# Cross attention: the sum over four heads moves from a VectorE reduction into four accumulating output products

**Profiler page.** How to read it: one execution, slowest core, us unless ns; L and a number is a source line. 1 busy time by engine, 2 the same in 40 slices (tenths; PEclk the granted TensorE clock), 3 DMA queues, 4 the chain that set the end, 5 groups by cost and what they waited for, 6 DMA issues and landing times. The chain is left out here.

```text
span 2157.6 us, 79866 instructions
## 1 busy us (share of the span) xinstructions
PE 1989.1 (92%) x26981; PEld 1475.4 (68%) x26982; DVE 1567.2 (73%) x5614; ACT 1263.4 (59%) x3636; POOL 1178.0 (55%) x1218
## 2 busy tenths in 40 slices
PE   8899999997999888869999999999789999989998
PEld 5577777774677667747777777777456666665897
DVE  7888888883777773558989898989667667654444
ACT  5555555554888523527777777777545555542332
POOL 3234344442888636637777777777266666634231
PEclk9999999997999979979999999999899999979999
DMA  7630000000000002311111111111220000000113
GB/s 229 205 126 0 0 0 0 0 1 1 1 0 0 1 19 63 91 72 39 38 37 37 37 37 37 37 37 59 102 83 0 0 0 0 0 2 31 39 48 99
DMA packets 48112, 86.63 MB, mean 40 GB/s; under 512 B 8608, under 2 KB 34208, under 8 KB 47392
## 3 DMA queue, kind: packets, MB, share of 16 engines
q1 hardware_dynamic: 42896, 74.84, 10.8%
q0 software_dynamic: 5120, 10.55, 1.5%
HBM read 72.73 MB, written 18.48 MB: 42 GB/s over the span
## 5 line engine op out<-in xcount | busy, mean ns | idle before, releaser
L2575 ACT ACTIVATE xat_scores<-xat_scores,xat_least 128x257 f32<-128x257 f32 x512 | 258.5, 505 | 84.3 <-DVE xat_least L2716 84.0
L2716 DVE CUSTOM_DVE_ANT_0 xat_scores<-bank,xat_mask_b 128x257 f32<-128x257 f32 x512 | 202.7, 419 | 51.4 <-PE bank L2421 45.3
L1109 POOL TENSOR_TENSOR gqa_rnorm<-gqa_norm_min,gqa_minus_half 128x12 f32<-128x12 f32 x64 | 145.8, 2278 | 104.7 <-DVE gqa_norm_min L1186 104.7
L2477 PE MATMUL bank<-ident,xat_scores 128*128 128x128 f32 x1024 | 189.7, 288 | 0.2 <-DVE xat_p_T L2723 0.2
L753 POOL TENSOR_TENSOR lin_q_softmax<-lin_q_exp,lin_q_rsum 128x512 f32<-128x512 f32 x64 | 66.7, 1042 | 223.4 <-DVE lin_q_rsum L814 223.4
L2477 PEld LDWEIGHTS bank<-ident,xat_scores 128*128 128x128 f32 x1024 | 116.2, 142 | 81.9 <-issue 43.8
L1427 POOL TENSOR_TENSOR bat_scores<-bat_scores,bat_max 128x512 f32<-128x512 f32 x128 | 130.4, 1040 | 32.6 <-DVE bat_max L1459 32.6
L1459 DVE CUSTOM_DVE_ANT_0 bat_scores<-bank,bat_causal_add 128x128 f32<-128x128 f32 x512 | 110.7, 286 | 47.2 <-PE bank L1315 47.2
L631 PEld LDWEIGHTS bank<-lin_w_v_out,lin_z_T 128*128 128x128 f32 x1024 | 119.1, 191 | 22.0 <-issue 20.2
L631 PE MATMUL bank<-lin_w_v_out,lin_z_T 128*128 128x128 f32 x1024 | 131.2, 281 | 1.3 <-ACT lin_z_T L683 1.3
L2621 POOL TENSOR_TENSOR xat_p_rsum_wide<-xat_p_rsum,xat_head_of_row 128x128 f32<-128x128 f32 x128 | 51.1, 400 | 146.2 <-DVE xat_p_rsum L2729 146.2
(11 more groups left out here) (361 smaller groups left out, 6019.9 us busy)
## 6 DMA issues: line engine op xcount, KB each, us to landing
glu_ctx_N<-in_ctxN SPq DMA_DIRECT2D x32, 576.0 KB, 3.7
xat_ctx_T<-in_ctxT SPq DMA_DIRECT2D x32, 516.0 KB, 3.5
xat_pad<-in_xat_pad SPq DMA_DIRECT2D x32, 128.5 KB, 3.3
expert_w<-in_glx_w SPq DMA_DIRECT2D x1, 4096.0 KB, 15.8
moe_rows<-in_moe_empty SPq DMA_DIRECT2D x1, 3120.0 KB, 15.4
moe_slot_row<-moe_rows SPq DMA_DIRECT2D x48, 65.0 KB, 1.9
slot_rows<-in_empty_rows SPq DMA_DIRECT2D x1, 2580.0 KB, 11.1
slt_rows<-slot_rows SPq DMA_DIRECT2D x40, 64.5 KB, 1.8
```

The costliest lines, as they stand in the source:

```text
L1109: pool.tensor_tensor(rn[h][:, :], sm[h][:, :], half_neg[:, :], ALU.pow).then_inc(rnorm, 1)
L2477: m = pe.transpose(dst[:, c * P:(c + 1) * P], sx[j % 2][:, g, c * P:(c + 1) * P], k.ident[:, :])
L2575: act.activation(sx[j % 2][:, g, :], sx[j % 2][:, g, :], ACT.Exp, bias=mn[j % 2][g][:, 0:1], scale=-1.0, accum_out=sm[j % 2][:, g:g + 1]). ...
L2716: dve.tensor_tensor_reduce(sx[j % 2][:, g, :], pS[g][:, 0:J], mb[slot][:, j, :], 1.0, BIG, ALU.add, ALU.min, mn[j % 2][g][:, 0:1]).then_in ...
```

**Starting point.**

| What | Value |
|---|---|
| Median of three runs | 2163.9 us |
| The profiled execution: its time, and its span | 2159.83 us, 2157.6 us |
| Busy over the span: PE, DVE, ACT, POOL | 92%, 73%, 59%, 55% |
| First and last start of the output product (64 matmuls) | 996.7 us, 1539.5 us |
| Busy from 1000 to 1500 us: PE, PEld, DVE, ACT, POOL | 492.25, 364.31, 450.83, 393.10, 362.66 us |
| Granted TensorE clock in that stretch | 1.00 of full speed |
| Output product, one matmul: least, median, largest | 275, 377, 579 ns |
| Head reduction on DVE, one of 128: least, median, largest | 339, 345, 376 ns |

**Reference program.**

```python
qh = (q @ Wq.T).reshape(B, Tq, H, hd).transpose(0, 2, 1, 3)
kh = (k @ Wk.T).reshape(B, Tk, H, hd).transpose(0, 2, 1, 3)
vh = (v @ Wv.T).reshape(B, Tk, H, hd).transpose(0, 2, 1, 3)
...
attn = jax.nn.softmax(scores, axis=-1)
out = jnp.einsum('bhqk,bhkd->bhqd', attn, vh)
out = out.transpose(0, 2, 1, 3).reshape(B, Tq, H * hd)
return out @ Wo.T
...
x = x + _L1_xattn_ref(...)
```

**Patch.**

`y` is now four products that accumulate in one bank, one for each head, with the same output weights. `o_mix` and `o_scale` write their unit to a buffer for the whole tile, 128 x (4 heads x 4 units x 32), so that the 128 columns of one head lie together. `o_sum` and its semaphore are gone.

```diff
-        om = [sb(f"o_mixed{i}", [P, QH, S]) for i in range(2)]
-        os_ = [sb(f"o{i}", [P, BT, S]) for i in range(2)]
+        om = [sb(f"o_of_heads{i}", [P, QH, BT, S]) for i in range(2)]
...
             def y(t, slot, at):
-                pe.wait_ge(o_kept, BT * t + BT)
+                pe.wait_ge(o_scaled, BT * t + BT)
                 dst = unit_bank(*at)
-                pe.matmul(dst[:, 0:P], os_[slot][:, :, :], wo[:, :], start=True, stop=True).then_inc(y_made, 1)
+                for h in range(QH):
+                    m = pe.matmul(dst[:, 0:P], om[slot][:, h, :, :], wo[:, :], start=(h == 0), stop=(h == QH - 1))
+                m.then_inc(y_made, 1)
...
-                wait(dve, o_kept, u - 1)
-                dve.scalar_tensor_tensor(out=om[j % 2][:, :, :], in0=va[j % 2][:, NC, :].rearrange("p (h q) -> p h q", q=S),
+                wait(dve, y_made, t - 1)
+                dve.scalar_tensor_tensor(out=om[slot][:, :, j, :], in0=va[j % 2][:, NC, :].rearrange("p (h q) -> p h q", q=S),
...
-                dve.tensor_tensor(om[j % 2][:, :, :], om[j % 2][:, :, :],
+                dve.tensor_tensor(om[slot][:, :, j, :], om[slot][:, :, j, :],
...
-            def o_sum(t, slot, j):
-                u = BT * t + j
-                dve.wait_ge(o_scaled, u + 1)
-                wait(dve, y_made, t - 1)
-                dve.tensor_reduce(os_[slot][:, j, :], om[j % 2][:, :, :].rearrange("p h q -> p q h"), AX,
-                                  ALU.add).then_inc(o_kept, 1)
...
-                    if more:
-                        o_sum(*two)
```

More of the change, by code:

```diff
@@ L2374, in stage_cross_attention @@
         t_made, pa_copied, pd_copied = sem("p_transposed"), sem("pT_copied_by_act"), sem("pT_copied_by_dve")
-        recip, no_made, o_kept = sem("recip_done"), sem("o_made"), sem("o_kept")
+        recip, no_made = sem("recip_done"), sem("o_made")
         o_mixed, vl_copied, p_spread, r_spread = sem("o_mixed"), sem("last_v_copied"), sem("last_p_spread"), sem("rsum_spread")
@@ L2811, in body @@
                     reciprocal(t, slot, 3)
-                    o_sum(t, slot, 2)
                     aggregate(dve, k, added, 2 * NT - 2, 0, NT - 1)
@@ L2815, in body @@
                     o_scale(t, slot, 3, (0, XX))
-                    o_sum(t, slot, 3)
                     add(t, (1, T1))
```

**Predicted.** Bound by a loop between DVE and TensorE: six added matmuls, 0.68 us less at most 0.1 hidden, times 32 tiles, add 19 to 22 us; removed reductions count nothing. Forecast 2184 us, between 2177 and 2189.

**After the run.** New time over old: 1.0086, so slower.

The changed kernel takes 2180.98 us (median of 4 runs, 2179.42 to 2182.08) against 2163.24 us for the kernel before in the same comparison (2160.33 to 2165.39): a ratio of 1.0086, with a 95% interval of 1.0073 to 1.0100. It is slower by 17.7 us.

What follows compares the result with a forecast made beforehand.

Steps and rivals of the forecast that it cites:

- The step that counted nothing for the removed reductions: DVE's tail of a slot: the 128 reductions, 345 ns each, some 44 us, lie almost wholly in slack; counted as nothing.
- 68 waits in 112 units: Sign of slack in DVE: from 1000 to 1500 us it waited 68 times for the scores, 38.5 us in all.
- The step that let DVE's strided writes cost what the old ones did: DVE's writes in the new layout: they should cost what the old ones did, so no time was added.
- The step that prices one added matmul at 0.11 us: Output product on TensorE: four matmuls take 0.61 us, one 0.27, so one more costs 0.11 and six cost 0.68 us.
- The step that multiplied by 32 tiles: Cross attention: 0.6 to 0.68 us added a tile, times 32 tiles, gives 19 to 22 us.
- nothing hid behind the last read: Output product beside DVE's last score read: at most 0.1 us of the added 0.68 us was to hide there.
- The loop of hand-overs: Between DVE and TensorE: next scores need the last bank read, the next read needs those scores; added products stand in it.
- The way to the other side: If DVE's list sets the pace: 33 us back against 21 paid, about 2152 us; faster by over 0.2%: 5%.

**Why the prediction was right, and where its sum was off.**

The prediction was 2184 us, between 2177 and 2189, and slower with a chance of 90%. The measured 2180.98 us lies in the range; the loss is 17.7 us, where 19 to 22 were summed. In what follows a slot is the time from the first score read of one unit to that of the next.

**The main cause.** The kernel became slower because three more products a tile stand in the one stretch of TensorE's list that the scores of the next unit wait for. With the reductions kept and only the products made four, the kernel took 2179.13 us against 2162.5, and the cross attention, from its first to its last score read, grew by 17.1 us, exactly as much as with the full change. In the trace of the changed kernel the product grew from 0.49 to 1.16 us, and the scores came 1.23 us after the last score read began instead of 0.56.

**The step that counted nothing for the removed reductions was right.** With the 128 reductions gone and one product, the kernel took 2160.91 us, a ratio of 0.9992 (0.9980 to 1.0004) to the kernel before, so by its interval they were worth 0.2% at most, and the stage took 0.4 us less. From 1000 to 1500 us DVE was busy for 25.0 us less and waited for the scores for 25.4 us more. The prediction had this from 68 waits in 112 units, which said nothing of the other 44; the run shows it for all. The slot at the end of a loop body does get 0.12 us shorter without the reductions (4.95 to 4.83), but a slot behind it (4.35 to 4.48) loses as much, and the sum of the eight slots of two tiles is 35.69 us with them and 35.70 without. The Trainium skill, in "VectorE: DVE Perf Modes", section "Rules for kernel authors", calls `tensor_reduce` the slowest DVE operation and advises to consider restructuring where it is on a hot path. Here a reduction took 345 ns of DVE and was not on the path, and taking 128 of them out was worth nothing that could be measured.

**The step that let DVE's strided writes cost what the old ones did was right.** The two that write the new buffer have medians of 347 and 283 ns, as before.

**The step that prices one added matmul at 0.11 us was right.** It came from rows of another product: four matmuls in 0.61 us, one in 0.27. Six more take 0.67 us in the trace after, and in the middle of a loop body two, four and eight matmuls give slots of 4.51, 4.73 and 5.18 us. The Trainium skill, in "TensorE: Matmul & The Clock Gate", section "Back-to-back issue gap", has about 81 ns for a matmul of 128 columns in a steady stream. By that figure six would be 0.49 us, an estimate; these float32 ones take 0.11 us each at a granted clock of 1.00 (2.4 GHz), and the measurement decides.

**The step that multiplied by 32 tiles was mis-sized.** It took the price to be 0.6 to 0.68 us in every tile. In the middle of a loop body (one pass of the loop handles two tiles) that holds: the slot with the product went from 4.50 to 5.18 us, by 0.68, and nothing hid behind the last read. In the slot that crosses from one pass of the loop to the next it went only from 4.95 to 5.38, by 0.43, and 13 slots are of that kind. The products of the last two tiles come behind the last score read, where no further scores wait for them. The 30 slots that are left of the 32 make 17.0 us together, 0.57 each in the mean. In the kernel before, the crossing slot was already 0.45 us longer than the other. Its timeline there:

```profile
1264.23 0.42 DVE L2716 CUSTOM_DVE_ANT_0 xat_scores<-bank,xat_mask_b 128x257 f32<-128x257 f32 x1
1264.36 0.30 PEld L2470 LDWEIGHTS bank<-xat_w_out,xat_o 128*128 128x128 f32 x2 [0.33 <-DVE xat_o_mixed L2744]
1264.36 0.49 PE L2470 MATMUL bank<-xat_w_out,xat_o 128*128 128x128 f32 x2
...
1265.05 0.32 PEld L2421 LDWEIGHTS bank<-xat_k_cos,xat_q_blocks 32*128 32x128 f32 x8 [0.39 <-DVE xat_least L2716]
1265.05 0.72 PE L2421 MATMUL bank<-xat_k_cos,xat_q_blocks 32*128 32x257 f32 x8 [0.20 <-issue]
```

The product started as soon after the last read as in the middle of the body, but the scores began 0.82 us after the start of that read and not 0.56, and PE shows 0.20 us of idle time with no releaser but issue. In the changed kernel this distance is 1.23 us in both places (1241.71 to 1242.94 at the end of a body). So part of the added product ran where TensorE had stood anyway.

That the turn of the loop causes the delay is borne out by the last pass, behind which the program goes straight on. The same slot with the same product then shows no such delay in the kernel before:

```profile
1514.21 0.41 DVE L2716 CUSTOM_DVE_ANT_0 xat_scores<-bank,xat_mask_b 128x257 f32<-128x257 f32 x1
1514.34 0.30 PEld L2470 LDWEIGHTS bank<-xat_w_out,xat_o 128*128 128x128 f32 x2 [0.32 <-DVE xat_o_mixed L2744]
1514.34 0.49 PE L2470 MATMUL bank<-xat_w_out,xat_o 128*128 128x128 f32 x2
...
1514.78 0.72 PE L2421 MATMUL bank<-xat_k_cos,xat_q_blocks 32*128 32x257 f32 x8
```

The scores begin 0.57 us after the start of the read, the slot is 4.60 us instead of 4.95, and with four products it is 5.28, 0.68 more, as in the middle. No kernel with another loop was run, and what in the turn takes the time stays open.

**The loop of hand-overs, and not TensorE's total load, sets the price.** PE is busy for 492 of 500 us in the kernel before, which reads as an engine with no room. Yet with three products of the same shape put ahead of the value product of the same slot, and nothing else changed, the kernel took 2170.29 us, a ratio of 1.0041 (1.0022 to 1.0060). The slots with the product grew by 6.4 us in all, where they grew by 17.0 with the products behind the scaling: by 0.32 us in the middle of a loop body, and by 0.08 at the turn. Ahead of the scaling they ran into the 0.32 us in which TensorE waited for it; behind it there is no such room. By the kernel's text this wait is not for the rows that the product multiplies, which are those of the tile before and are scaled two slots earlier: the product takes over the bank from which the scaling of its slot reads. No run gave it another bank. The Trainium skill says in "Perfetto Trace Analysis", section "Identifying the Most-Contended Engine", that matmul busy time is a bad measure of how near an engine is to its limit, since matmuls are pipelined. The traces agree: with PE busy for 98% of the stretch, 0.67 us of added matmuls a tile still found room for half of their time or more.

**The way to the other side** was that DVE's list sets the pace and the kernel falls to some 2152 us. The run without reductions and with one product, which gave nothing, rules it out.

**What to carry to other kernels.**

Where two engines hand work to each other in a loop, first find for each slot which of them arrives last, and price work only between that arrival and the next hand-over. Work taken from the tail of the engine that then waits becomes waiting; work put in front of the hand-over is paid in full, and the same work a microsecond earlier, ahead of a wait, cost 6.4 us here instead of 17.0. Look at the slots one by one, and at both sides of the turn of an unrolled loop, before multiplying a price by the number of tiles.

**What the runs showed of the hardware that was not expected.**

The slot that crosses the turn of the loop is 0.45 us longer than the same slot in the middle of the body (4.95 against 4.50 us in the kernel before), with the same instructions in it. The difference is 0.32 us with the reductions gone and one product, 0.21 us with two products or with three more products placed ahead of the scaling, and 0.20 us with four products, with or without the reductions. So some 0.2 us of it did not shrink in any of these kernels, and the rest could be filled with TensorE's work. In the last pass, which does not turn back, the difference is 0.10 us, before (4.60) as with four products (5.28).
